# Message stage: the four swaps of u and v are issued between the eighth and the ninth shuffle of a channel

### What does this kernel compute?

```python
qz_u = qz @ u.T * SCALE        # u, v: (16 channels * rank 64, 128)
qz_v = qz @ v.T * SCALE        # both reshaped to (batch, channel, 1024, 64)
message_F = jnp.einsum('bcsr,bctr->bcst', qz_u, qz_v)
qh = jax.nn.sigmoid(message_F)                          # 1024 x 1024 per batch and channel
qh_v1 = jnp.einsum('bcst,bctr->bcsr', qh, qz_v)         # needs qh with t on the partitions
qh_v2 = jnp.einsum('bcst,bcsr->bctr', qh, qz_u)
message_G = (qh_v1 @ u + qh_v2 @ v) * SCALE             # heads put together again, added to x
```

### What does the change do?

`shuffle` takes the numbers of its groups, and the wait for the transposed blocks stands in `body`. The sixteen shuffles of the first half are issued eight and eight, with the wait for the low parts and the four swaps between them. The transfers, their sizes, their semaphores and the queue stay the same.

```diff
-            def shuffle(n, g):
-
-                sp.wait_ge(turn_ready, 8 * n + 4 * g + 4)
-                for i in range(4):
+            def shuffle(n, g, groups):
+                for i in groups:
                     for j in range(4):
                         sp.dma_start(sigT[g][j * STACK:(j + 1) * STACK, i, :, :, :],
                                      turned[g][i * STACK:(i + 1) * STACK, j, :, :, :]).then_inc(shuffled[g], 16)
...
             def body(b, c, n, p):
-                shuffle(n, 0)
+                sp.wait_ge(turn_ready, 8 * n + 4)
+                shuffle(n, 0, range(2))
                 if not final(n):
                     swap(n + 1, 1 - p)
-                shuffle(n, 1)
+                shuffle(n, 0, range(2, 4))
+                sp.wait_ge(turn_ready, 8 * n + 8)
+                shuffle(n, 1, range(4))
             channels(sp, body)
```

### Where does the old version spend its time?

How to read it: one execution, slowest core, us unless ns; L and a number is a source line. 1 busy time by engine, 2 the same in 40 slices (tenths; PEclk the granted TensorE clock), 3 DMA queues, 4 the chain that set the end, 5 groups by cost and what they waited for, 6 DMA issues and landing times. The chain is left out here.

```text
span 3607.7 us, 57873 instructions
## 1 busy us (share of the span) xinstructions
PE 3026.0 (84%) x19138; PEld 1833.9 (51%) x19139; DVE 1930.3 (54%) x3524; ACT 1448.5 (40%) x2372; POOL 465.8 (13%) x473
## 2 busy tenths in 40 slices
PE   2899989997679928998998989999989999966894
PEld 2555555554558824444444444444444444445783
DVE  6786867664745544444544444444444444464554
ACT  1555556554234413333333333334333334322441
POOL 1000000000161130101001010001010001006133
PEclk8999999998679959999999999999999999966997
DMA  0000000000322117777777777777777777723122
GB/s 27 1 1 2 1 2 1 1 1 28 113 66 65 55 47 168 175 181 183 177 170 175 181 183 176 167 170 177 180 181 170 171 172 175 173 66 99 42 66 63
DMA packets 202841, 383.31 MB, mean 106 GB/s; under 512 B 47793, under 2 KB 112186, under 8 KB 202554
## 3 DMA queue, kind: packets, MB, share of 16 engines
q1 hardware_dynamic: 193178, 359.25, 42.2%
q0 software_dynamic: 9504, 22.04, 2.1%
HBM read 35.07 MB, written 26.21 MB: 17 GB/s over the span
## 5 line engine op out<-in xcount | busy, mean ns | idle before, releaser
L1904 DVE STREAM_TRANSPOSE m_turned<-m_sig 128x1024 f32<-128x1024 f32 x512 | 613.4, 1227 | 664.6 <-ACT m_sig L1817 664.2
L1817 ACT ACTIVATE m_sig<-m_f_ps 128x1024 f32<-128x1024 f32 x512 | 496.3, 1021 | 1030.6 <-PE m_f_ps L1688 1030.6
L1701 PE MATMUL m_v_ps<-m_sig,m_tok 128*64 128x512 f32 x2048 | 512.1, 622 | 0.0
L1713 PE MATMUL m_v_ps<-m_sigT,m_tok 128*64 128x256 f32 x4096 | 466.4, 381 | 6.5 <-DMA m_sigT<-m_turned 6.5
L583 ACT ACTIVATE a_prob<-a_score 128x512 f32<-128x512 f32 (+3 forms) x688 | 345.1, 528 | 258.7 <-PE a_score L383 176.5
L789 DVE TENSOR_REDUCE a_maxima<-a_unit 128x1 f32<-128x512 f32 (+5 forms) x688 | 374.3, 597 | 93.4 <-PE a_unit L360 65.3
L1713 PEld LDWEIGHTS m_v_ps<-m_sigT,m_tok 128*64 128x64 f32 x4096 | 294.6, 138 | 214.9 <-issue 77.7
L380 PE MATMUL a_score<-a_qmT,a_kT 128*128 128x512 f32 (+3 forms) x768 | 311.6, 430 | 46.8 <-ACT a_prob L583 29.5
L357 PE MATMUL a_unit<-a_kT,a_qT 128*128 128x512 f32 (+3 forms) x768 | 288.1, 411 | 10.4 <-DVE a_maxima L789 3.3
L1688 PE MATMUL m_f_ps<-m_swap_hi,m_own_lo 64*128 64x512 f32 x512 | 188.1, 447 | 125.3 <-DMA m_swap_lo<-m_own_lo 122.9
L1841 POOL TENSOR_TENSOR m_own_lo<-m_uv,m_own_hi 128x1024 fp32r<-128x1024 f32 x64 | 152.0, 2374 | 981.0 <-ACT m_own_hi L1802 981.0
(11 more groups left out here) (272 smaller groups left out, 4922.1 us busy)
## 6 DMA issues: line engine op xcount, KB each, us to landing
m_sigT<-m_turned SPq DMA_DIRECT2D x2048, 128.0 KB, 2.5
m_swap_hi<-m_own_hi SPq DMA_DIRECT2D x64, 256.0 KB, 3.2
m_swap_lo<-m_own_lo SPq DMA_DIRECT2D x64, 256.0 KB, 3.8
f_t_rows<-sent_rows SPq DMA_DIRECT2D x162, 64.0 KB, 1.9
result_rows<-f_y_rows SPq DMA_DIRECT2D x160, 64.0 KB
m_swap_hi<-m_own_hi SPq DMA_DIRECT2D x64, 128.0 KB, 3.3
m_swap_lo<-m_own_lo SPq DMA_DIRECT2D x64, 128.0 KB, 3.6
sent_rows<-f_zeros POOLq DMA_DIRECT2D x2, 2560.0 KB, 19.2
```

The source lines that it names most:

```text
L1701: mm = pe.matmul(v2_ps[h * RANK:(h + 1) * RANK, :], tok[p][:, j + s * SIDE, 0, :], sig[j % 2][s][:, h * HALF:(h + 1) * HALF], start=(j == ...
L1713: mm = pe.matmul(v1_ps[h * RANK:(h + 1) * RANK, g * 2 * P:(g + 1) * 2 * P], tok[p][:, jj, 1, :], sigT[g][:, :, 2 * h:2 * h + 2, jj, :].rea ...
L1817: act.activation(sig[j % 2][s][:, :], f_ps[s][:, :], ACT.Sigmoid).then_inc(sig_ready, 1)
L1904: dve.transpose(turned[g][:, :, q, :, :], sig[j % 2][s][:, :].rearrange("p (t j a) -> p j t a", j=4, a=STACK)).then_inc(turn_ready, 1)
```

### How fast was the old version?

| what | value |
|---|---|
| time, median of 3 runs (lowest, highest) | 3612.47 us (3600.7, 3613.3) |
| profiled execution: time, span | 3609.47 us, 3607.7 us |
| 1300:3100 us, inside the message stage: TensorE busy, granted clock, DMA share | 1600.16 of 1800 us, 0.97, 0.74 |
| one shuffle: size, issue to landing (x2048) | 128 KB, 2.5 us |
| one swap: size, issue to landing (x64 each) | 128 or 256 KB, 3.2 to 3.8 us |
| VectorE, block transpose (x512) | 613.4 us busy |
| ScalarE, sigmoid (x512) | 496.3 us busy |

### What did the forecast say?

The prediction took TensorE to set the message stage's pace, with a hole at each channel start. 122.9 - 7.7 = 115 us, less some 8 us, gave 3612 - 107 = 3505 us, 3488 to 3555 eight times in ten.

### Faster or slower?

The kernel now needs 4.1% less time.

The kernel takes 3461.77 us (median of 8 runs, 3458.26 to 3465.2), against 3610.25 us before in the same comparison (8 runs, 3600.7 to 3614.0). The ratio is 0.9592, 95% interval 0.9581 to 0.9603: 148.5 us less. The profiled execution after spans 3461.7 us.

The account below looks back on a forecast made before the run.

Parts of the forecast that it names:

- The hole of about 1.85 us a channel: Message stage, channel start: TensorE's idle wait for the swapped u and v, 118.4 us in 61 waits, predicted to close.
- the 115 us of the sum: Message stage: idle time expected to go, 122.9 us of waiting for swaps less 7.7 us for the longest wait.
- the queue would not stall: Before the swaps: first eight shuffles out at 2207.8, after GpSimd had the swaps' source ready at 2206.07.
- The eight shuffles that now stand behind the swaps would still be in time: First half: issued 2.6 us later, landed at 2218.7, with 2 us of margin before TensorE reads them.
- the way to a slower kernel: Moved shuffles late by 2.6 us in 63 channels: 166 us lost against 115 us gained, 3663 us; slower given 0.04.
- The margin of almost 5 us: Channel start: last swap lands near 2213.5, almost 5 us before TensorE is free at 2218.3.
- Sum: 122.9 - 7.7 = 115 us, less some 8 us: Message stage: swap wait less the longest wait, less returning waits, giving a gain of 107 us.
- The 8 us taken off: Message stage: deduction of some 8 us from the gain for waits that come back in uneven channels.
- The 7.7 us that the sum left standing for the first channel: Message stage: longest wait for the swaps, 7.7 us, assigned to the first channel and subtracted from the 122.9 us.

### Why the kernel got faster by more than was forecast

The forecast was 107 us, to 3505 us with 3488 as the low end; measured were 148.5 us, to 3461.8 us. The direction and the mechanism were right, and the size of the gain was off by two terms left out and one deduction for waits that never came.

**What caused the gain.** Once per channel TensorE waited for the swapped u and v, which were issued behind all sixteen shuffles of a half in the one queue. With the swaps behind eight of them they land before TensorE asks for them: the wait went from 122.9 to 7.5 us. That it is the place in the queue, through the landing, was shown by moving the swaps alone: behind 8, 14, 16 and 18 shuffles (the last two of the 18 are from the second half) the median step from channel to channel was 25.95, 26.59, 27.90 and 33.18 us, and the kernel took 3462, 3511, 3610 and 3905 us. The prediction began with TensorE as the engine that sets the pace of the stage. In the old loop it was the landing of the swaps: with ten more matmuls for TensorE in the hole the median step stayed, 27.85 us. The sum didn't depend on this, since it took only the hole.

**Steps that held.** The hole of about 1.85 us a channel would close: it did, 115.4 us, against the 115 us of the sum. The low parts of u and v, which GpSimd writes and the swaps carry, would be ready when the eight shuffles are out, so that the queue would not stall: the new trace lists no wait of SyncE for them between 1400 and 3400 us. The eight shuffles that now stand behind the swaps would still be in time: TensorE's wait for shuffles was 6.5 us before and 7.1 us after, so the way to a slower kernel, in which each channel lost 2.6 us on them, did not happen. The margin of almost 5 us that was given for the swaps was too large. It was read from a channel whose extra transposes keep TensorE until 2218.3. In the new trace TensorE asks 6.6 us after the last swap is issued, at the median, and the swap takes 3.4 us to land: 3.2 us, and 2.3 us in the channel shown, which is enough.

**The step that failed: "Sum: 122.9 - 7.7 = 115 us, less some 8 us".** It took the idle time of the hole for its whole cost, and then took something off. What the runs showed in its place is 148.5 us: the 115.4 us of idle time that went, a clock that no longer falls, and a fixed cost of each hole beside its idle time.

- *The clock.* Behind the longer holes TensorE's granted clock fell from 1.00 to 0.50. In the old kernel TensorE waited for the swaps 63 times, each for more than 0.3 us; in 12 of the 14 holes that lasted over 2 us the clock fell in the hole or just behind it, and in 1 of the 49 shorter ones. The two exceptions are the first, of 5.61 us, where the clock stood at 0.50 already, and one of 3.38 us at 1911 us, behind which it stayed at 1.00; its length alone doesn't decide. Each fall cost TensorE busy time, which no row of waits lists. With the swaps left where they were and most of the hole filled with useless matmuls, the falls were gone but for two channels beside the first, and the kernel was 15.5 us shorter (9 to 22 us). With the swaps two shuffles later than before the holes were 4.68 us at the median, the clock fell in every channel behind the first, and busy time grew by 113 us.
- *The start and the end of a hole.* Around a hole of 1.66 us of idle time the two trains of matmuls stood 1.94 us further apart than they do without it. Over 63 channels the 0.28 us come to 17.6 us. With the swaps behind fourteen shuffles the median hole was 0.36 us and the step 0.64 us longer than after the change: 0.28 us again. That the last matmuls drain and the first ones fill the engine in this time is a reading of the traces; no run took it apart.
- *The 8 us taken off* for waits that come back in uneven channels: they did not come back. The 7.7 us that the sum left standing for the first channel were a misreading that came out right by luck: the wait of 7.7 us was the second channel's and the first one's was 5.6 us; after the change these two are 1.9 and 5.6 us, 7.5 in all.

With these, 115.4 + 15.5 + 17.6 = 148.5 us, the measured difference; the term of the clock alone has an interval of 9 to 22 us, so that the sum meets the figure so closely is luck. In the two profiles themselves TensorE's busy time fell by 37.8 us, and 37.8 - 17.6 leaves 20.2 us to the clock. The table of before gave a reason to look: its granted clock of 0.97 for the stage is below 1.00, though it doesn't say where the time at 0.50 lies.

The Trainium skill, on its page "TensorE: Matmul & The Clock Gate", section "HAM oscillation — how this bites in real kernels", describes a loop whose wait for a DMA lets TensorE's clock drop again on each pass. The trace with the longest holes agrees (every channel, 381.9 us at 0.50 in all); in the kernel before it was one channel in five (12 of 62). The same page, "Step-by-step: what each phase is for", says that the drain of one matmul overlaps with the fill of the next when they follow each other closely; the 0.28 us per hole agrees in direction, and no run here shows how much of it this overlap is.

### What carries over to other kernels?

Where one queue carries transfers for several consumers, order them by when each is needed and not by which data are ready first: here eight transfers could go 2.6 us later at no cost, and the four behind them were the ones that TensorE stood waiting for. A wait that comes back on every pass of a loop can cost more than the idle time that the profile lists for it, as here: compare the step of the loop with and without the hole, and look at the granted clock in small windows behind the wait. To learn what the clock costs, fill the hole with work that nobody needs; where the loop is paced by what ends the wait, and the median step stays as it did here, what the kernel gains by that is the clock's part.

### What did the runs show of the hardware?

In the kernel before the clock fell from 1.00 to 0.50 at eleven holes of 2.07 to 3.04 us, and stayed at 1.00 at one of 3.38 us; the channels with time at 0.50, without the first, took 29.6 to 31.8 us instead of 27.9. Ten extra matmuls per channel, which filled most of the hole, made the kernel 15.5 us shorter (9 to 22 us). A hole cost 0.28 us beside its idle time, whether that was 1.67 or 0.36 us. And a later swap did not cost in proportion: two shuffles earlier than before gained 101 us, two later cost 293 us, with a second wait of the queue in each channel (121 waits of SyncE for transposed blocks instead of 63) and the slow clock in every channel.
